# Expert step of a mixture-of-experts kernel: down products moved between gate half and up half, third tile moved to the banks of the down products

### What does this kernel compute?

```python
g = jnp.einsum('ech,emh->ecm', buf, Wg)
u = jnp.einsum('ech,emh->ecm', buf, Wu)
out = jnp.einsum('ecm,ehm->ech', jax.nn.silu(g) * u, Wd).reshape(E * C, H)
yk = out[slot].reshape(T, K, H)
y = jnp.sum(yk * topk_w[..., None].astype(yk.dtype), axis=1)
```

### What does the change do?

TensorE's step becomes: gate half, down products of the expert before, up half, turn of the next expert's rows, third tile (before: gate half, up half, turn, down products, third tile). The third tile of the first 65 experts goes to banks 4 and 5, the down products' own. So the third tile now waits until the output rows are read out, and the down products wait for the sum of the third tile. ScalarE and VectorE move the weights' first part behind the activations, and the output rows ahead of the sum of the up half.

```diff
+        def sum_bank(e, i):
+            return (2, 6, 6 if isinstance(e, int) and e > E else 4)[i]
+        def sums(e, i, lo):
+            return PS[:, sum_bank(e, i):sum_bank(e, i) + 2, lo:lo + CAP]
...
 # ScalarE
                 keep_x_lo(e, 0)
                 if back:
                     hi_act(e - 1, q, 1)
+                    hi_gu(e + 1, q, 0)
+                hi_gu(e + 1, q, 1)
+                if back:
+                    rows_out(e - 1, q)
                 keep_x_lo(e, 1)
+                hi_x(e + 1, q)
                 silu(e, 0)
                 hi_d(e, par, 0)
                 hi_d(e, par, 1)
-                if back:
-                    rows_out(e - 1, q)
                 hi_act(e, par, 0)
...
 # VectorE
                     gated(e - 1, 1)
-                    if more:
-                        lo_gu(e + 1, q, 0)
                 gu_sum(e, 0)
                 if back:
                     lo_act(e - 1, q, 1)
+                    lo_gu(e + 1, q, 0)
+                lo_gu(e + 1, q, 1)
+                if back:
+                    rest_out(e - 1, q)
                 gu_sum(e, 1)
+                lo_x(e + 1, q)
                 gated(e, 0)
                 lo_d(e, par, 0)
                 lo_d(e, par, 1)
-                if back:
-                    rest_out(e - 1, q)
                 lo_act(e, par, 0)
...
 # TensorE
             def expert_single(e, par):
-                pe.wait_ge(s_cg, 3 * e + 2)
+                if isinstance(e, int) and e > E:
+                    pe.wait_ge(s_cg, 3 * e + 2)
+                elif later(e):
+                    pe.wait_ge(s_ota, e)
+                    pe.wait_ge(s_ot2, e)
...
             def expert_down(e, par):
                 pe.wait_ge(s_wdlo, 3 * (e + 1))
-                if later(e):
-                    pe.wait_ge(s_ota, e)
-                    pe.wait_ge(s_ot2, e)
-                else:
-                    pe.wait_ge(s_res, NSH)
+                pe.wait_ge(s_cg, 3 * e + 3)
...
-            def stepC(e, par, back=True, more=True):
-                expert_pair(e, par)
-                if more:
-                    turn_x(e + 1, 1 - par)
+            def stepC(e, par, back=True):
+                expert_half(e, par, 0)
                 if back:
                     expert_down(e - 1, 1 - par)
+                expert_half(e, par, 1)
+                turn_x(e + 1, 1 - par)
                 expert_single(e, par)
```

More of the change, by code:

```diff
@@ L366, in build @@
         HOT_STEPS = (0, 2, 4, 6, 7, 8, 9, 10, 12, 14, NTOK)
-        def sums(i, lo):
-            return PS[:, 2:4, lo:lo + CAP] if i == 0 else PS[:, 6:8, lo:lo + CAP]
+        def sum_bank(e, i):
+            return (2, 6, 6 if isinstance(e, int) and e > E else 4)[i]
+        def sums(e, i, lo):
+            return PS[:, sum_bank(e, i):sum_bank(e, i) + 2, lo:lo + CAP]
         def of_sums(t, i):
@@ L774, in keep_x_lo @@
                     act.wait_ge(s_cg, 3 * e + i - 2)
-                nc.scalar.activation(of_sums(xlC, i), sums(i, CAP), ACT.Copy).then_inc(s_cxlc, 1)
+                nc.scalar.activation(of_sums(xlC, i), sums(e, i, CAP), ACT.Copy).then_inc(s_cxlc, 1)
             def silu(e, j):
@@ L805, in stepC @@
                     silu(e - 1, 1)
-                    if more:
-                        hi_gu(e + 1, q, 0)
                 keep_x_lo(e, 0)
@@ L810, in stepC @@
                     hi_act(e - 1, q, 1)
-                if more:
-                    hi_gu(e + 1, q, 1)
+                    hi_gu(e + 1, q, 0)
+                hi_gu(e + 1, q, 1)
+                if back:
+                    rows_out(e - 1, q)
                 keep_x_lo(e, 1)
-                if more:
-                    hi_x(e + 1, q)
+                hi_x(e + 1, q)
                 silu(e, 0)
@@ L1347, in gu_sum @@
                     dve.wait_ge(s_cac, 2 * e + i // 2 - 1)
-                v.tensor_tensor(of_sums(guC, i), sums(i, 0), of_sums(xlC, i), ALU.add).then_inc(s_cg, 1)
+                v.tensor_tensor(of_sums(guC, i), sums(e, i, 0), of_sums(xlC, i), ALU.add).then_inc(s_cg, 1)
             def gated(e, j):
@@ L1382, in stepC @@
                     lo_act(e - 1, q, 1)
-                if more:
-                    lo_gu(e + 1, q, 1)
+                    lo_gu(e + 1, q, 0)
+                lo_gu(e + 1, q, 1)
+                if back:
+                    rest_out(e - 1, q)
                 gu_sum(e, 1)
-                if more:
-                    lo_x(e + 1, q)
+                lo_x(e + 1, q)
                 gated(e, 0)
@@ L1760, in deferred_down @@
                 if e == E:
-                    pe.wait_ge(s_ota, E)
+                    pe.wait_ge(s_cg, 3 * E + 3)
                 for m in range(3):
@@ L1769, in deferred_down @@
                 last.then_inc(s_vd, 1)
-            def expert_pair(e, par):
-                pe.wait_ge(s_xlo, e + 1)
-                if later(e):
[L1774 to L1778, removed]
-                        else:
[L1780 to L1794, removed]
@@ L1796, in expert_single, with expert_half @@
-            def expert_single(e, par):
-                pe.wait_ge(s_cg, 3 * e + 2)
[L1798 to L1807, removed]
+            def expert_half(e, par, u):
+                if u == 0:
+                    pe.wait_ge(s_xlo, e + 1)
+                    if later(e):
+                        pe.wait_ge(s_cg, 3 * e - 2)
+                elif later(e):
+                    pe.wait_ge(s_cg, 3 * e - 1)
+                else:
+                    pe.wait_ge(s_res, NSH - 1)
+                for k in range(KH):
+                    if u == 0 and k % 2 == 0:
+                        pe.wait_ge(s_wglo, 2 * e + k // 2 + 1)
+                    wh, wl = expert_weights(e, par, u, k, 0)
+                    of_hi(e, par, 2 + 4 * u, k, MT[0], wh, first=(k == 0))
+                    of_lo(e, par, 2 + 4 * u, k, MT[0], wl, last=(k == KH - 1))
+                    wh, wl = expert_weights(e, par, u, k, 1)
+                    if k == 0:
+                        of_hi(e, par, 3 + 4 * u, k, MT[1], wh, first=True)
+                        of_lo(e, par, 3 + 4 * u, k, MT[1], wl)
+                    else:
+                        of_lo(e, par, 3 + 4 * u, k, MT[1], wl)
+                        last = of_hi(e, par, 3 + 4 * u, k, MT[1], wh, last=(k == KH - 1))
+                last.then_inc(s_cgu, 1)
@@ L1808, in expert_down @@
+            def expert_single(e, par):
+                if isinstance(e, int) and e > E:
+                    pe.wait_ge(s_cg, 3 * e + 2)
+                elif later(e):
                     pe.wait_ge(s_ota, e)
@@ L1811, in expert_down @@
                     pe.wait_ge(s_res, NSH)
+                for u in range(2):
+                    for k in range(KH):
+                        wh, wl = expert_weights(e, par, u, k, 2)
+                        of_hi(e, par, sum_bank(e, 2) + u, k, P, wh, first=(k == 0))
+                        last = of_lo(e, par, sum_bank(e, 2) + u, k, P, wl, last=(k == KH - 1))
+                last.then_inc(s_cgu, 1)
+            def expert_down(e, par):
+                pe.wait_ge(s_wdlo, 3 * (e + 1))
+                pe.wait_ge(s_cg, 3 * e + 3)
                 for m in range(3):
@@ L1850, in over_tiles @@
                     last.then_inc(s_f, 1)
-            expert_pair(E + 1, 1)
+            expert_half(E + 1, 1, 0)
+            expert_half(E + 1, 1, 1)
             deferred_down(E, 0)
```

### Where does the old version spend its time?

How to read it: one execution, slowest core, us unless ns; L and a number is a source line. 1 busy time by engine, 2 the same in 40 slices (tenths; PEclk the granted TensorE clock), 3 DMA queues, 4 the chain that set the end, 5 groups by cost and what they waited for, 6 DMA issues and landing times. The chain is left out here.

```text
span 1122.7 us, 21786 instructions
## 1 busy us (share of the span) xinstructions
PE 1071.2 (95%) x6480; PEld 955.9 (85%) x6482; DVE 910.3 (81%) x1701; ACT 700.3 (62%) x1173; POOL 442.8 (39%) x362
## 2 busy tenths in 40 slices
PE   3999989999999999999999999999999999999973
PEld 3788876687889899999999999999999999999962
DVE  7778763367876798898998989899898998989972
ACT  3222234132243678888787887878878788887861
POOL 4454320000000244545455464554555455454323
PEclk9999999999999999999999999999999999999987
DMA  4463236120152899999999999999999999999938
GB/s 180 127 219 120 93 109 245 38 76 1 48 171 77 265 267 270 276 280 266 281 272 275 271 274 284 266 280 266 277 280 277 279 267 279 274 272 284 264 64 150
DMA packets 68881, 240.41 MB, mean 214 GB/s; under 512 B 12431, under 2 KB 12559, under 8 KB 59694
## 3 DMA queue, kind: packets, MB, share of 16 engines
q1 hardware_dynamic: 39886, 170.02, 44.2%
q0 software_dynamic: 28960, 69.96, 29.9%
HBM read 198.19 MB, written 48.36 MB: 220 GB/s over the span
## 5 line engine op out<-in xcount | busy, mean ns | idle before, releaser
L1752 PE MATMUL PS<-xT,parts 128*128 128x384 f32 (+1 forms) x1536 | 424.1, 347 | 1.0 <-DVE guC L1348 1.0
L1756 PE MATMUL PS<-xT,parts 128*128 128x192 f32 (+3 forms) x1584 | 333.0, 251 | 0.0
L596 POOL DMA_INDIRECT out<-ot,tokc x128 | 200.3, 1565 | 302.9 <-ACT ot L795 241.6
L1756 PEld LDWEIGHTS PS<-xT,parts 128*128 128x128 f32 (+1 forms) x1584 | 280.2, 180 | 2.8
L1321 DVE TENSOR_TENSOR parts<-raw,parts 128x1408 fp32r<-128x1408 f32 x132 | 214.1, 1623 | 56.6 <-ACT parts L751 56.6
L1752 PEld LDWEIGHTS PS<-xT,parts 128*128 128x128 f32 (+1 forms) x1536 | 252.3, 179 | 5.6 <-DVE guC L1348 1.3
L587 POOL DMA_INDIRECT xg<-token_rows,gtok x128 | 160.8, 1256 | 90.3 <-issue 44.7
L751 ACT ACTIVATE parts<-raw 128x1408 fp32r<-128x1408 f32 x132 | 180.2, 1367 | 0.0
L1817 PE MATMUL PS<-parts,actC 128*128 128x512 f32 (+1 forms) x576 | 170.7, 404 | 0.0
L775 ACT ACTIVATE xlC<-PS 128x384 f32<-128x384 f32 x198 | 95.0, 480 | 72.6 <-PE PS L1756 66.9
L1327 DVE TENSOR_TENSOR parts<-raw,parts 128x512 fp32r<-128x512 f32 (+1 forms) x198 | 130.2, 686 | 0.0
(11 more groups left out here) (229 smaller groups left out, 1742.5 us busy)
## 6 DMA issues: line engine op xcount, KB each, us to landing
raw<-wgu SPq DMA_DIRECT2D x66, 1408.0 KB, 7.1
raw<-wdA SPq DMA_DIRECT2D x66, 512.0 KB, 4.9
raw<-wdB SPq DMA_DIRECT2D x66, 192.0 KB, 7.0
raw<-ctxT SPq DMA_DIRECT2D x4, 1024.0 KB, 10.0
token_rows<-x_rows SPq DMA_DIRECT2D x1, 4096.0 KB, 22.4
out<-fb POOLq DMA_DIRECT2D x8, 512.0 KB, 11.0
xrow<-x_rows SPq DMA_DIRECT2D x15, 256.0 KB, 3.0
out<-xrow SPq DMA_DIRECT2D x15, 256.0 KB, 3.4
```

Source lines behind the costliest of these rows:

```text
L596: pool.indirect_dma_start(out, bass.IndirectOffsetOnAxis(ap=tokc[0:n, e, c:c + 1], axis=0), ot[0:n, par, c, :], None, bounds_check=T - 1, ...
L1752: return mm(PS[0:r, bank, 0:2 * CAP], w, xT[:, par, k, :, :].rearrange("p t n -> p (t n)"), start=first, stop=last)
L1756: return mm(PS[0:r, bank, 0:n], w, xT[:, par, k, 0, 0:n], start=False, stop=last)
```

### What were the times without the change?

| | before |
|---|---|
| time, median of 3 | 1126.93 us (1125.7 to 1128.47) |
| profiled execution | 1124.4 us, its span 1122.7 us |
| busy over the span: TensorE, VectorE, ScalarE, GpSimd | 95%, 81%, 62%, 39% |
| busy from 580 to 740 us: TensorE, VectorE, ScalarE | 160.00, 145.01, 130.04 us |
| granted TensorE clock and DMA share in that stretch | 1.00, 0.96 |

### Did it help?

Run time went up by 7.1%.

The changed kernel took 1207.49 us (median of four runs, 1204.9 to 1208.65) against 1127.12 us: a ratio of 1.0713, 95% interval 1.07 to 1.0726. That is 80.4 us more, or 80.4 / 64 = 1.26 us for each of the 64 steps that hold down products. The profiled execution's span is 1206.9 us.

What follows compares the result with a forecast made beforehand. TensorE was taken as the bound, with no products removed. A chain of 4.84 us plus up to 0.2 against 4.41 us gave 0.6 us waiting a step, 38 us over about 63 steps: 1165 us, range 1147 to 1177 us.

Steps and rivals of the forecast that it cites:

- TensorE bound, and nothing to gain: Steps over the experts: TensorE busy 160.00 of 160.00 us; moving its products removes none, so no time is won.
- the chain up to the sum: From turn's end to third tile's sum: 4.84 us plus up to 0.2 against TensorE's 4.41; wait 0.6 us a step.
- and last the sum of the third tile: VectorE's queue before the down products: claimed the chain they wait for ends with this sum, within 3.97 us of VectorE work.
- the output copies: Ahead of the third tile: the wait for the last expert's output copies should just be met.

### Why was the prediction wrong, and where it was right?

The kernel got slower, as forecast, but by twice the amount: 80.4 us instead of 38 us, 1207.49 us against a range that ended at 1177 us.

**Main cause.** In every step TensorE stands still for about 1.2 us ahead of the down products, until VectorE has made the low part of the third down weight. It is the last link of a chain through VectorE's queue that begins with the turn of the next expert's rows; the change leaves only the third tile and a gate half between this turn and the down products, where the up half, the next turn and the down products of another expert stood as well. The trace puts the wait on that operation 55 times with 56.1 us in all, counted from the modelled end of the product before. In the step read, TensorE is through with the gate half at 729.71 us and starts the down products at 730.89 us. These 1.18 us are 0.34 us until the sum of the third tile is done, 0.60 us more until the third down weight is, and 0.24 us until TensorE starts. With the down products waiting for that weight only before their second tile, nothing else changed, the kernel took 1162.99 us: 44.5 of the 80.4 us were this one link. With the turn put ahead of the up half alone it took 1180.93 us in one execution, and with both edits 1137.19 us, and TensorE was busy for 160.00 of 160 us again.

**Right: TensorE bound, and nothing to gain.** It had no idle time in the expert steps before, and the change removes no product.

**Right in its pieces, too large in its size: the chain up to the sum.** I had named turn, ScalarE's copy, low part, gated product, two down weights, activations, slot weights and the sum of the third tile. I had put 4.84 us on it from the turn's end and up to 0.2 us for the turn's overlap with the next products, against 4.41 us of TensorE's work: 0.6 us of waiting for the sum. The trace has 4.64 us (725.41 to 730.05) and 4.52 us (725.19 to 729.71), and the sum is done only 0.34 us after TensorE is through. TensorE's work is longer because the third tile now stands right behind the turn: its first product takes 0.26 us to the next one (725.19 to 725.45), where it took 0.17 us before (730.93 to 731.10). VectorE takes its work in program order: ScalarE had delivered its copy of the third tile at 728.65 us, and VectorE came to the sum at 729.50 us, with the activations and the slot weights done. This is what the Trainium skill says in "TensorE: Matmul & The Clock Gate", section "Architectural detail: the array is 16× 32×32, not 1× 128×128": the queues of ScalarE and VectorE are strictly first in, first out; the trace agrees, with these 0.85 us.

**Wrong: "and last the sum of the third tile".** The chain was ended one operation too early. The down products also wait for all three low parts of their weights, a line that stands unchanged in both versions, and in VectorE's order the third of them comes directly after that sum. Before, it ended at 724.33 us and the down products began at 727.37 us, so this wait cost nothing; I took it for settled because the diff did not touch it. These are the two lines in the kernel before:

```profile
723.65 0.68 DVE L1327 TENSOR_TENSOR parts<-raw,parts 96x512 fp32r<-96x512 f32 x1
...
727.37 0.95 PE L1817 MATMUL PS<-parts,actC 128*128 128x512 f32 x3
```

In the changed kernel it added 730.65 - 730.05 = 0.60 us of work, and TensorE began 0.24 us after it, where it began 0.06 or 0.13 us after the sum once the sum was the last. Without this wait ahead of the first tile the kernel took 1162.99 us, 2 us from the forecast of 1165 us, but that closeness is in part luck. TensorE then waited 0.31 us a step for the sum, half of the 0.6 us forecast, and the third tile started 0.15 us later behind the turn, which was forecast as nothing. Together these are 0.46 of the 0.57 us by which a step of that kernel is longer than before (averages of 51 steps, 11.41 against 10.84 us).

**Right in the changed kernel, and only there: the output copies.** The wait for the last expert's rows to leave the shared banks, now ahead of the third tile, is met: VectorE is done with them at 724.50 us (723.75 + 0.75), and the third tile begins at 725.19 us. Once the third down weight is waited for later, it is no longer met: the third tile then starts 0.15 us after VectorE is done with these rows, in every step.

**Not the shared banks, in the main.** With the third tile back in the up half's banks and the rest as changed, one execution took 1205.85 us. That edit also makes the third tile wait for the sum of the up half, so it replaces one wait for a bank by another. In the changed kernel itself the down products start behind the weight, which comes 0.60 us after the sum, so the wait for the sum adds nothing to it. Once the weight is out of the way, the sum of the third tile is what is waited for, and the earlier turn closes this second wait.

**Open.** The 10 us by which the kernel with the later wait and the earlier turn is still slower than the one before. A step takes 11.02 us there (turns from 457.83 to 1030.83 us, 52 steps) against 10.84 us, with no idle time shown. The trace puts 0.12 of these 0.18 us at the start of the third tile: from the last product of the up half to the second of the third tile it takes 0.47 us on average, and 0.35 us with the earlier turn alone. The third tile starts 0.15 us after VectorE is done with the output rows, in every step, and VectorE takes these rows 0.03 us after the low parts of the next gate and up weights (724.33 to 724.36). So most of what is left is the wait for these rows to leave the shared banks, an estimate of 0.12 x 64 = 8 us; no run took it away, and the rest stays open. The change from the turn to other products does not account for it: the first product after the turn takes longer in both kernels, 0.26 us instead of 0.17 to 0.20 us there (384 columns) and 0.31 us instead of 0.23 us before (512 columns).

### What carries over to other kernels?

When an order of work is moved, write down every wait of the instruction group that moved, and not only those that the diff edits: a wait that used to be met 3 us early can become the last one. Where engines work in program order, such a wait ends when everything ahead of it in the other engine's queue has been done, so follow that queue to the last operation waited for. Place each wait right ahead of the first instruction that needs it: moving one wait from the first tile to the second gave back 44.5 us here. When the longest wait is gone, read the trace again: two shorter ones, for the sum and for the output rows, came out from behind it.

### What did the runs show of the hardware?

TensorE's granted clock stayed at 1.00 from 580 to 740 us although it stood still for about 1.2 us in every 12.1 us. Its busy time hides small losses: 160.00 of 160 us in the kernel before and in the one with the later wait and the earlier turn, yet 1054 and 1037 products in it. The Trainium skill, "Perfetto Trace Analysis", section "Identifying the Most-Contended Engine", calls the busy share of matmuls no good measure of how near a kernel is to its limit; this pair of rows agrees. From the end of the VectorE operation that was waited for to TensorE's first product it took 0.24 us (0.28 us in a few steps) behind the third down weight in the changed kernel, and 0.24 us with the earlier turn alone. It took 0.06 and 0.13 us by turns behind the sum with the weight waited for later, 0.33 and 0.06 us by turns behind the weight with the third tile back in its old banks, and 0.15 us in every step behind the output rows in the two kernels that waited for them. What makes the difference was not tried.
